# Self attention scores in 64-row tiles with a main and a rest pass, and single maxima in a ring of three

## The edit

The scores of a head are formed in two matmuls of 64-row tiles that add into one PSUM bank: the main parts with the two rows of the maximum (50 rows), then, after a semaphore for the first, the rest (48 rows). Two heads, a pair, stand in the two halves of the partitions and run together. q is laid out by pair; the gap is no longer cleared, and the ones in k are set in two blocks of 32 partitions. The scores have two buffers of two banks, one for each pair; an exponential covers 1,024 elements instead of 512. The maxima have a ring of three banks and are taken one at a time, 512 elements each. The order on TensorE is: maxima pair, main and rest of the first pair, main of the second, maxima pair, rest of the second, values of the step before. The store of the maximum rows is eight transfers instead of four.

```diff
-                for quad in range(4):
-                    dst = q[gl][MAX_ROW:MAX_ROW + 2, half].rearrange("s h (a g i) -> s (h a) g i", g=4, i=32)
-                    sp.dma_start(dst[:, :, quad], max_rows_t[32 * quad:32 * (quad + 1), half]
-                                 ).then_inc(max_in[half], 16)
+                for odd in range(2):
+                    first = main_rows(odd).stop
+                    dst = q[gl][first:first + 2, odd, 2 * half:2 * half + 2].rearrange("s h (a g i) -> s (h a) g i", g=4, i=32)
+                    for quad in range(4):
+                        at = 32 * quad + 16 * odd
+                        sp.dma_start(dst[:, :, quad], max_rows_t[at:at + 16, half]).then_inc(max_in[half], 16)
...
-                pe.wait_ge(max_taken, PAIRS * (NG * b + gl - 1) + n + 1)
+                first = 1 if (gl, n) == (0, 0) else 0
+                pe.wait_ge(max_taken, MAXIMA * (NG * b + gl - 1) + 2 * n - 1 + first + 2)
                 for odd in range(2):
                     h = 2 * pair + odd
                     rows = main_rows(h)
-                    mm = nc.tensor.matmul(for_max[:, n % 2, odd], q[gl][rows, half, h, tile * P:(tile + 1) * P],
+                    mm = nc.tensor.matmul(for_max[:, (MAXIMA * gl + 2 * n + odd) % 3],
+                                          q[gl][rows, odd, 2 * half + pair, tile * P:(tile + 1) * P],
                                           k[gl][rows, h, keys * HALF:(keys + 1) * HALF], start=True, stop=True)
-                mm.then_inc(max_scores, 1)
...
-                pe.wait_ge(exp_done, unit_before(b, UNITS * gl + w) + 3)
-                nc.tensor.matmul(scores[:, (UNITS * gl + w) % 3], k[gl][0:KT_ROWS, h, tile * P:(tile + 1) * P],
-                                 q[gl][0:KT_ROWS, half, h], start=True, stop=True).then_inc(scores_done, 1)
+                    mm.then_inc(max_scores, 1)
...
+                if rest:
+                    pe.wait_ge(main_done, UNITS * (NG * b + gl) + v + 1)
+                else:
+                    pe.wait_ge(exp_done, UNITS * (NG * b + gl) + v - 1 + 2)
+                for odd in range(2):
+                    h = 2 * pair + odd
+                    rows = rest_rows(h) if rest else main_rows(h, KM)
+                    mm = nc.tensor.matmul(scores[:, pair, odd], k[gl][rows, h, tile * P:(tile + 1) * P],
+                                          q[gl][rows, odd, 2 * half + pair], start=not rest, stop=rest)
+                mm.then_inc(scores_done if rest else main_done, 1)
...
                 for step in range(1, 17):
-                    score(step, 2)
-                    values(b, gl, step - 1)
                     if not last:
                         max_pair(*following, 2 * step - 2)
-                    score(step, 3)
-                    score(step + 1, 0)
+                    at = (b, gl, step) if step < 16 else (*following, 0)
+                    if step < 16 or not last:
+                        form_scores(*at, 0, False)
+                        form_scores(*at, 0, True)
+                        form_scores(*at, 1, False)
                     if not last:
                         max_pair(*following, 2 * step - 1)
-                    score(step + 1, 1)
+                    if step < 16 or not last:
+                        form_scores(*at, 1, True)
+                    values(b, gl, step - 1)
...
-                nc.vector.tensor_reduce(halves[:, half, first:first + 5:4, keys], for_max[:, n % 2], AX.X,
+                nc.vector.tensor_reduce(halves[:, half, at, keys:keys + 1], for_max[:, (MAXIMA * gl + m) % 3], AX.X,
                                         ALU.max).then_inc(max_taken, 1)
...
-                nc.scalar.activation(probs[:, step % 2, h], scores[:, (UNITS * gl + w) % 3], ACT.Exp,
+                nc.scalar.activation(probs[:, step % 2, 2 * pair:2 * pair + 2], scores[:, pair], ACT.Exp,
                                      scale=float(D) ** -0.5).then_inc(exp_done, 1)
...
-                    for h in range(HG):
+                    for pair in range(2):
                         if step < 16:
-                            exponential(b, gl, 4 * step + h)
+                            exponential(b, gl, step, pair)
                         elif not last:
-                            exponential(*following, h)
-                        if h == 1 and step in (8, 16):
+                            exponential(*following, 0, pair)
+                        if pair == 0 and step in (8, 16):
                             copy_sums(b, gl, step // 16)
```

More of the change, by code:

```diff
@@ L34 @@
 KP = MAIN * D
-MAX_ROW = KP
-KT_ROWS = 64 + KP
+KM = KP + 2
 VW = 32
@@ L53, with main_rows, rest_rows @@
 QK_LOAD = 16 * (4 * PARTS)
[L54 to L66, removed]
+def main_rows(h, count=KP):
+    return slice(64 * (h % 2), 64 * (h % 2) + count)
+def rest_rows(h):
+    return slice(64 - 64 * (h % 2), 64 - 64 * (h % 2) + KP)
 def load_qk(sp, t, q, k, b, gl, done):
@@ L76, in load_qk @@
             src = t["parts"][0, b, Q_STACK[j], heads, :].rearrange("(h d) (a l) -> d a h l", d=D, a=2)
-            sp.dma_start(q[rows, :, odd::2], src[:, :, odd::2]).then_inc(done, 16)
+            sp.dma_start(q[rows, odd].rearrange("d (a h) l -> d a h l", a=2), src[:, :, odd::2]).then_inc(done, 16)
             src = t["parts"][1, b, K_STACK[j], heads, :].rearrange("(h d) l -> d h l", d=D)
@@ L217, in for_maxima @@
                 rows = main_rows(h)
-                nc.tensor.matmul(for_max[:, n % 2], u["q0"][rows, half, h, tile * P:(tile + 1) * P],
+                nc.tensor.matmul(for_max[:, n % 2], u["q0"][rows, h % 2, 2 * half + h // 2, tile * P:(tile + 1) * P],
                                  u["k0"][rows, h, keys * HALF:(keys + 1) * HALF],
@@ L269, in _ @@
         def _(pool):
-            q_gap, k_gap = clear_gaps(u["q0"], u["k0"])
-            nc.gpsimd.memset(q_gap, 0.0).then_inc(k_ones_done, 1)
-            nc.gpsimd.memset(k_gap, ONES).then_inc(k_ones_done, 1)
+            for first in (32, 96):
+                nc.gpsimd.memset(u["k0"][first:first + 32], 1.0).then_inc(k_ones_done, 1)
             pool.wait_ge(k_ones_done, 2)
@@ L352, in self_attention @@
         all_sums = sb("all_sums", [P, NB - 1, H * L // P], F32)
-        scores = ps("scores", [P, 3, HALF])
-        for_max = ps("for_max", [P, 2, 2, HALF])
+        scores = ps("scores", [P, 2, 2, HALF])
+        for_max = ps("for_max", [P, 3, HALF])
         acc = ps("acc", [P, HALF])
@@ L367, in self_attention @@
         max_in = [sem(f"max_in{n}") for n in range(2)]
+        main_done = sem("main_done")
         scores_done = sem("scores_done")
@@ L387, in every_group @@
                 body(NB - 1, gl, gl == NG - 1)
-        UNITS = 64
-        BATCH = NG * UNITS
+        UNITS = 32
+        MAXIMA = 64
         PAIRS = 32
-        MAX_ROWS_LOAD = 16 * 4
+        MAX_ROWS_LOAD = 16 * 8
         def after(b, gl, n=1):
             return b + (gl + n) // NG, (gl + n) % NG
-        def unit_before(b, w):
-            return BATCH * b + (w - 2 if w >= 3 else (0, -2, -1)[w])
         block = ctx.enter_context(nc.Block())
@@ L478, in _ @@
             for gl in range(1, SLOTS - 1):
-                sp.wait_ge(q_gap_done, gl)
-                sp.wait_ge(k_gap_done, gl)
+                sp.wait_ge(k_ones_done, 2 * gl)
                 load_group(0, gl)
-            sp.wait_ge(q_gap_done, SLOTS - 1)
-            sp.wait_ge(k_gap_done, SLOTS - 1)
+            sp.wait_ge(k_ones_done, 2 * (SLOTS - 1))
             every_group(sp, body)
@@ L500, in max_pair, with form_scores @@
                     rows = main_rows(h)
-                    mm = nc.tensor.matmul(for_max[:, n % 2, odd], q[gl][rows, half, h, tile * P:(tile + 1) * P],
+                    mm = nc.tensor.matmul(for_max[:, (MAXIMA * gl + 2 * n + odd) % 3],
+                                          q[gl][rows, odd, 2 * half + pair, tile * P:(tile + 1) * P],
                                           k[gl][rows, h, keys * HALF:(keys + 1) * HALF], start=True, stop=True)
-                mm.then_inc(max_scores, 1)
-            def form_scores(b, gl, w):
-                half, tile, h = w // 32, w // 4 % 8, w % 4
-                if w % 32 == 0:
+                    mm.then_inc(max_scores, 1)
+            def form_scores(b, gl, step, pair, rest):
+                half, tile, v = step // 8, step % 8, 2 * step + pair
+                if step % 8 == 0 and pair == 0 and not rest:
                     pe.wait_ge(max_in[half], MAX_ROWS_LOAD * (NG * b + gl + 1) + 1)
-                pe.wait_ge(exp_done, unit_before(b, UNITS * gl + w) + 3)
-                nc.tensor.matmul(scores[:, (UNITS * gl + w) % 3], k[gl][0:KT_ROWS, h, tile * P:(tile + 1) * P],
-                                 q[gl][0:KT_ROWS, half, h], start=True, stop=True).then_inc(scores_done, 1)
+                if rest:
[8 more added lines that the diff above has]
+                mm.then_inc(scores_done if rest else main_done, 1)
             def values(b, gl, step):
@@ L523, in values @@
```

(64 more changed lines are left out.)

7 lines of the change are left out of this document (2 added, 5 removed).

## The program it belongs to

```python
qkv = (x @ qkv_w.T + qkv_b).reshape(B, L, 3, H, D).transpose(2, 0, 3, 1, 4)
q, k, v = (qkv[0], qkv[1], qkv[2])
q = apply_rotary(q, cos, sin)
k = apply_rotary(k, cos, sin)
attn = jnp.einsum('bhqd,bhkd->bhqk', q, k) * D ** (-0.5)
attn = jax.nn.softmax(attn, axis=-1)
out = jnp.einsum('bhqk,bhkd->bhqd', attn, v)
...
```

## Baseline

| | us |
|---|---|
| time, median of 3 | 1764.04 |
| profiled execution, its time | 1772.46 |
| profiled execution, its span | 1770.5 |
| TensorE matmul busy | 1430.0 (81%) |
| VectorE busy | 1306.5 (74%) |
| ScalarE busy | 911.8 (51%) |
| maxima of the self attention (L577, VectorE) | 565.8 |
| exponentials (L635, ScalarE) | 530.7 |
| values (L527, TensorE) | 281.8 |
| scores (L513, TensorE; two groups of rows) | 238.4 and 84.2 |

### One profiled run, no edit

The page is one execution under the profiler, slowest core; times in us unless marked ns, Lnnn a source line. Parts: engine busy times, 40 slices in busy tenths (PEclk is TensorE's granted clock), DMA queues, the critical chain, the costliest instruction groups (busy, mean ns, idle before and its releaser), DMA issues. The chain is left out here.

```text
span 1770.5 us, 23598 instructions
## 1 busy us (share of the span) xinstructions
PE 1430.0 (81%) x6826; PEld 637.2 (36%) x6826; DVE 1306.5 (74%) x1775; ACT 911.8 (51%) x1472; POOL 433.7 (24%) x360
## 2 busy tenths in 40 slices
PE   5977575899989998999999977887767876877523
PEld 4844220122212221222222224665545555545402
DVE  3346587688878886888888725769877986887666
ACT  1223211577767775777777751237613751573170
POOL 2032211000000000000000003426473547446355
PEclk9988765899999998999999998999888988988756
DMA  7446732322222221122220122040004001100000
GB/s 228 203 160 232 222 135 63 100 58 55 56 57 53 56 55 49 39 57 55 56 80 13 45 88 73 0 130 1 1 29 126 0 0 38 44 1 0 16 8 24
DMA packets 98330, 119.80 MB, mean 68 GB/s; under 512 B 17120, under 2 KB 75424, under 8 KB 96160
## 3 DMA queue, kind: packets, MB, share of 16 engines
q1 hardware_dynamic: 95648, 109.95, 20.7%
q10 hardware_dynamic: 2560, 8.39, 1.2%
HBM read 69.46 MB, written 40.17 MB: 62 GB/s over the span
## 5 line engine op out<-in xcount | busy, mean ns | idle before, releaser
L577 DVE TENSOR_REDUCE halves<-self_for_max 128x2 f32<-128x1024 f32 x480 | 565.8, 1220 | 111.4 <-PE self_for_max L501 110.7
L635 ACT ACTIVATE self_probs<-self_scores 128x512 f32<-128x512 f32 x1024 | 530.7, 605 | 213.9 <-PE self_scores L513 209.8
L527 PE MATMUL self_acc<-self_probs,self_v 128*32 128x512 f32 x2048 | 281.8, 615 | 2.4 <-issue 1.4
L513 PE MATMUL self_scores<-self_q,self_k 112*128 112x512 bf16 x768 | 238.4, 386 | 8.7 <-ACT self_probs L635 4.0
L1068 PE MATMUL tok_y_ps<-tok_vo,tok_pT 128*128 128x256 f32 x640 | 163.4, 416 | 32.0 <-DVE tok_rp L1342 30.1
L501 PE MATMUL self_for_max<-self_k,self_q 48*128 48x512 bf16 x768 | 151.9, 392 | 15.3 <-DMA self_k<-parts 11.7
L563 POOL TENSOR_TENSOR x<-x,proj_b 128x2048 f32<-128x2048 f32 x1 | 4.5, 4523 | 630.4 <-DMA x<-in_x 630.4
L1068 PEld LDWEIGHTS tok_y_ps<-tok_vo,tok_pT 128*128 128x128 f32 x640 | 133.7, 212 | 64.7 <-DVE tok_rp L1342 27.3
L1025 PE MATMUL tok_s_ps<-tok_qk,tok_rT 128*128 128x462 f32 (+1 forms) x384 | 142.6, 522 | 5.4 <-DVE tok_e L1366 3.3
L501 PEld LDWEIGHTS self_for_max<-self_k,self_q 48*128 48x128 bf16 x768 | 37.0, 93 | 264.7 <-issue 239.6
L1054 PE MATMUL tok_t_ps<-ident,tok_e 128*128 128x128 f32 x320 | 56.4, 318 | 85.6 <-POOL tok_e L1270 57.4
(11 more groups left out here) (149 smaller groups left out, 1919.4 us busy)
## 6 DMA issues: line engine op xcount, KB each, us to landing
parts<-qkv_part SPq DMA_DIRECT2D x48, 256.0 KB, 2.5
self_q<-parts SPq DMA_DIRECT2D x144, 64.0 KB, 2.7
self_k<-parts SPq DMA_DIRECT2D x144, 64.0 KB, 2.4
qkv_swapped<-qkv_plain ACTq DMA_DIRECT2D x32, 256.0 KB, 2.4
values<-qkv_v_ext SPq DMA_DIRECT2D x32, 256.0 KB, 2.7
self_v<-values SPq DMA_DIRECT2D x16, 512.0 KB, 4.6
cross_vo<-cm_vo_out SPq DMA_DIRECT2D x4, 1280.0 KB, 4.5
tok_vo<-cross_vo SPq DMA_DIRECT2D x4, 1280.0 KB, 8.5
```

The costliest lines, as they stand in the source:

```text
L513: nc.tensor.matmul(scores[:, (UNITS * gl + w) % 3], k[gl][0:KT_ROWS, h, tile * P:(tile + 1) * P], q[gl][0:KT_ROWS, half, h], start=True, s ...
L527: mm = nc.tensor.matmul(acc[VW * h:VW * (h + 1)], v[gl % 2][:, tile, h], probs[:, step % 2, h], start=(tile == 0), stop=(tile == 7), tile_ ...
L577: nc.vector.tensor_reduce(halves[:, half, first:first + 5:4, keys], for_max[:, n % 2], AX.X, ALU.max).then_inc(max_taken, 1)
L635: nc.scalar.activation(probs[:, step % 2, h], scores[:, (UNITS * gl + w) % 3], ACT.Exp, scale=float(D) ** -0.5).then_inc(exp_done, 1)
```

## Measured

The edit cost 1.3% of the run time.

| | before | after |
|---|---|---|
| time, median (us) | 1765.25 (6 runs, 1760.83 to 1771.05) | 1788.9 (6 runs, 1784.93 to 1793.11) |
| ratio to before | | 1.0134, 95% interval 1.011 to 1.0159 |
| profiled execution: time, span (us) | 1772.46, 1770.5 | 1787.94, 1786.1 |
| stretch of the self attention (us) | 753.97 | 775.57 |

The change makes the kernel 23.65 us slower. The stretch in the last line runs from the last combination of maxima in the stage before (at 292.25 and at 286.98 us) to the start of the last of the 256 blocks of values matmuls (at 1046.22 and at 1062.55 us), so before the change the self attention ran to about 1047 us, not to 1010. It is the better measure of two single executions: the stage before the stretch varied by 9 us among traces of kernels in which it is the same (those of the experiments), and what follows it takes 724.3 us before and 723.6 us after.

The account below looks back on a forecast made before the run. TensorE was taken to set the pace of the steps. Losses of 14 us at copies of the sums, 5 in the last group and 3 at the first loads, 22 less 10 gained, gave 1776 us, between 1742 and 1806.

Parts of the forecast that it names:

- the last group: Last group of the self attention: without maxima to fill gaps, the change adds about 5 us.
- the plain step: Steady step of the self attention: 2.68 us in place of 2.72, 0.04 less over 240 steps, 10 us gained.
- the ring of three banks: Maxima in a steady step: VectorE nearly full at 2.5 to 2.7 us, the ring delays the second pair slightly.
- the start: First loads of the self attention: the change adds about 3 us.
- steps with a copy: Sums copied twice a group: ScalarE's next exponential waits, costing about 0.8 us; 0.45 us added 31 times, 14 us.
- three changes of tile shape: TensorE in a step: three of five shape changes go, as scores and maxima both use 64-row tiles, about 0.3 us.
- 0.25 us of idling: First pair's scores in a step: the rest waits for its main part to leave the array, about 0.25 us idle.

## Afterwards

### Why the prediction was right in direction and too small

The prediction had the kernel 12 us slower: 22 us lost (14 in steps that copy the sums, 5 in the last group, 3 at the first loads) less 10 gained in plain steps. It became 23.65 us slower, and the self attention in the two traces is 21.6 us longer. The step of the prediction that failed is the plain step: it took TensorE's own order as what sets the pace and had the ring of three banks delay the second pair of maxima only "slightly", and it forecast 10 us gained, where 3.6 us were. Next to it, two others were off: rows of maxima that come late behind the first loads stood in no term and cost 5.9 us, and the start was put at 3 us and cost 6.3.

The main cause of the measured outcome is that in 30 steps, two in each group of four heads, the copy of the sums holds up an exponential whose single buffer the next step needs, with VectorE's turn of the maxima almost as long beside it, and that eight stores of maximum rows in place of four delay what waits behind them in the SyncE queue. The steps with a copy went from 3.12 to 3.51 us on average, plain ones from 2.72 to 2.705; counted above the plain step, those with a copy cost 12.3 us more than before. With the copy moved behind both exponentials, the turn spread over three steps and four stores issued from ScalarE's queue, the kernel took 1761.5 us, 0.9976 of before (0.9957 to 0.9996), in place of 1.0134. These edits take away more than the change had added (a step with a copy takes 2.8 us with them, 3.12 before the change), and they were not tried on the kernel before; so they show that these two places hold the time, and the 12.3 us are read from the traces.

**The steps with a copy: right.** The prediction had 0.8 us a copy and 14 us more in all; measured were about 0.8 us and 12.3. It named ScalarE alone, and that was half of it: with only the copy moved behind the second exponential, the kernel gained 7.5 us and these steps stayed at about 3.3 us, since VectorE turns the maxima in the same step, 0.87 us, and a ring of three banks lets TensorE go ahead by one maximum only. With that turn (the maxima split into two rows and transposed) spread over three steps as well they took 2.8 us. With it spread and the copy where the change has it they stayed at 3.5. That the term came out right though VectorE's part was left out is in part luck: the two delays stand side by side and are of nearly the same length.

**The plain step: the step that failed.** The prediction had 2.68 us in place of 2.72, with TensorE's own order as the bound: three changes of tile shape gone, about 0.3 us, and 0.25 us of idling come, as the second matmuls of the first pair's scores (the rest) wait for the first (the main part). These two terms were about right; the rest starts 0.22 us later than streaming alone would let it. The step measured 2.705 us, 3.6 us gained in all instead of 10. Filling the wait for the rest, by putting both main parts first, left the step at 2.70 to 2.73 us. What binds is the ring: the second pair of maxima waits until VectorE has taken the first maximum of the first pair, 1.17 us after that pair starts. With both main parts first and the copy late, in steps right behind one with a copy, TensorE stood free for 0.28 us in front of it, and the step still took 2.70 us. In the order of the change TensorE would be ready 0.06 us earlier. That looks small, but over 240 steps it is some 14 us (an estimate from that gap), more than the whole gain that was forecast, and nothing gained in front of this wait counts. A deeper ring of maxima was not tried.

**The start: a term that was mis-sized.** It was put at 3 us and measured 6.3 up to the third block of values matmuls. The first maxima came 4.0 us later after the stage before: four more stores ahead of the loads take 2.6 us, and 1.7 us are a cast of the maxima on VectorE (below). The order in a step adds the other 2.3 us: the values of the first step used to run ahead of the wait for the first loads, and now stand behind the maxima that need those loads. That puts the second block of values 4.0 us later, one step at the lower clock (granted clock 0.50 from 315 to 319 us, a step of 4.17 us), and 1.7 us come back, since before the change the next step ran at that clock too (4.44 us) and now takes 2.70.

**The row stores later on: a term that was left out.** The prediction counted the eight stores only at the first loads. The SyncE queue is busy almost without a break through the first group, and TensorE waited 3.3 us for the rows of the second, 0.9 us before; with the clock at half behind that wait, it cost 5.9 us. Splitting the stores of the kernel before in the same way, with nothing else changed, cost it 11 us (ratio 1.0062, 1.0043 to 1.0082). Moving four of the eight to ScalarE's queue in the kernel after took that wait away and gave 7.5 us in the trace, about 5.5 us by the times, where the intervals overlap. So the cost of the doubled stores is shown, and its size only as 5 to 11 us.

**The last group: too high.** Put at 5 us, measured 1.4 us: without maxima a step takes 2.45 us in place of 2.40, and the late rows cost it one wait of 0.9 us.

**What stayed open.** In the group after the last loop, VectorE waits for the sums that come back from memory; the ring of three passes that wait on to TensorE sooner, 4.8 us instead of 3.4, and with the clock behind it (0.53 of full from 932 to 941 us) this cost some 3.8 us. It was seen in the traces and not tried by itself, and its size isn't firm: in the traces of kernels with this ring the place cost 6.2 to 9.8 us above plain steps, 9.1 in the one of the change and 5.2 before. The places where the loop goes round cost 16.0 us after and 20.5 before, and 17.5 in the kernel before with split stores, whose loop is the same, so their share in the difference can't be told.

The forecast came as near as it did partly by luck: 5.3 us too much for copies and the last group, and the 4.6 us at the loop that no one forecast, stand against 19.4 us too little for plain steps, start, late rows and the group after the last loop.

### What to carry to other kernels

Count a change at the steps that aren't like the others: the plain steps here gave 3.6 us, and the two steps in sixteen with extra work took 12.3 us, since with one score buffer for each pair a delay of the exponentials reached TensorE at once. A wait named as slight has to be held against the gain of the same step: 0.06 us stood against a forecast gain of 0.04. When two engines do extra work in the same step, taking one away shows mostly the other: the late copy alone took 0.2 us off such a step, both edits together 0.7. Count transfers by number as well as by bytes: eight stores took 5.3 us of the queue where four with the same bytes took 2.7, and that delayed all that stood behind them.

### What the runs showed of the hardware

A cast of 16 elements a partition on VectorE lasted as long as a memset on GpSimd that ran beside it. In the kernel after, whose memsets write 4,096 bf16 elements:

```profile
287.67 14.18 POOL L558 MEMSET self_k<- 32x4096 bf16 x4 [56.53 <-POOLq L83]
287.80 3.41 DVE L590 CAST self_parts_max<-neg_max 128x16 bf16<-128x16 f32 x1 [0.64 <-PEq L83]
291.25 0.18 DVE L592 TENSOR_TENSOR self_parts_max<-neg_max,self_parts_max 128x16 bf16<-128x16 f32 x1
291.45 0.21 DVE L596 STREAM_TRANSPOSE self_max_rows_t<-self_parts_max 128x32 bf16<-128x32 bf16 x1
291.59 3.18 DVE L590 CAST self_parts_max<-neg_max 128x16 bf16<-128x16 f32 x1
```

One memset takes 3.50 us, and both casts end with one; elsewhere the same cast takes 0.17 us. In the kernel before the memsets wrote the same bytes as 2,048 f32 elements, 1.82 us each, and the cast took 1.70 us. The Trainium skill, "SBUF — State Buffer", section "Who interferes with whom", has VectorE and GpSimd share one pair of ports under an exclusive lock, held for a whole instruction; the trace agrees for this cast, while the subtraction and the transpose right behind it took 0.18 and 0.21 us.

TensorE's clock after a wait, as stretches of the kernel after (the columns are us, busy time and instructions of each engine, then the granted clock, DMA share and GB/s):

```profile
359.00:363.00 4.00, 0.70 (x8) 0.13 (x4) 1.77 (x3) 0.70 (x1) 0.00 (x0) 0.94 0.02 2
363.00:370.00 7.00, 6.88 (x30) 1.25 (x30) 3.33 (x8) 3.39 (x4) 0.00 (x0) 0.50 0.03 7
370.00:374.00 4.00, 3.93 (x24) 0.71 (x20) 2.38 (x4) 1.53 (x3) 0.00 (x0) 0.66 0.11 25
374.00:400.00 26.00, 24.70 (x192) 5.98 (x188) 23.91 (x43) 18.85 (x21) 0.00 (x0) 1.00 0.36 88
```

TensorE waited 3.3 us for the rows in the first stretch. In the next 7 us the granted clock is 0.50, the lower of its two levels (1.2 GHz), and then it comes back to 1.00. The steps behind the wait took 4.95 and 3.78 us in place of 3.47 and 2.70, and the step with the wait itself 7.18 us in place of 2.70: 7.0 us more than ordinary steps in all for a wait of 3.3 us. Before the change a wait of 0.9 us at the same place was followed by no fall of the clock (1.00 from 358 to 366 us) and cost 1.1 us.
